# Issuing the adds and the next tokens ahead of the next expert's weights

### What is the reference?

```
logits = clip(xf @ Wr); top_v, top_i = top_k(logits, 2)      # T = 8192 tokens, D = 256
top_p  = exp(top_v - max) / sum
pos    = place of the token in its expert's list; kept = pos < cap   # cap = 2560
xe     = the tokens of each expert, (8, cap, 256)
h      = silu(xe @ W1) * (xe @ W3)                            # (8, cap, 1024)
ye     = h @ W2                                               # (8, cap, 256)
out[token] += top_p * kept * ye
return x + out
```

### Which lines change?

In a step of POOL in the expert stage, the choice of the weights' rows and their fetch move from behind the table's fetch to the end of the step, behind the adds and the token fetches.

```diff
@@ -801,12 +801,12 @@
                     if exists(s, 2):
                         pick_group(s + 2, j + 2)
                         fetch_table(s + 2, j + 2)
-                        pick_weight(s + 2, j + 2)
-                        fetch_weights(s + 2, j + 2)
                     if exists(s, -1):
                         add(s - 1, j - 1)
                     if exists(s, 2):
                         fetch_tokens(s + 2, j + 2)
+                        pick_weight(s + 2, j + 2)
+                        fetch_weights(s + 2, j + 2)
```

### What does the profiler show before the change?

How to read it: one execution, slowest core, us unless ns; L and a number is a source line. 1 busy time by engine, 2 the same in 40 slices (tenths; PEclk the granted TensorE clock), 3 DMA queues, 4 the chain that set the end, 5 groups by cost and what they waited for, 6 DMA issues and landing times.

```text
span 2088.7 us, 42860 instructions
## 1 busy us (share of the span) xinstructions
PE 1979.5 (95%) x14078; PEld 1634.4 (78%) x14078; DVE 1425.2 (68%) x3233; ACT 1122.7 (54%) x2011; POOL 878.2 (42%) x797
## 2 busy tenths in 40 slices
PE   5799999999999998489999999999999999999997
PEld 4576767777777776379898898988989889898896
DVE  6787888888888887456565665656666566665662
ACT  2465666666666666245454554545545455554552
POOL 3233333434433342244454444544445444464532
PEclk8899999999999999699999999999999999999998
DMA  3466555666665564124343141341415314134131
GB/s 108 130 136 129 141 132 128 138 131 137 143 138 136 129 138 120 65 98 147 87 157 87 27 149 28 102 149 30 149 26 163 88 27 147 24 100 144 26 87 20
DMA packets 144738, 221.46 MB, mean 106 GB/s; under 512 B 28471, under 2 KB 124348, under 8 KB 141408
## 3 DMA queue, kind: packets, MB, share of 16 engines
q1 hardware_dynamic: 106768, 110.23, 22.6%
q0 software_dynamic: 37840, 109.54, 18.9%
HBM read 223.69 MB, written 59.94 MB: 136 GB/s over the span
## 4 chain that ended last, share of the span: by engine, by line
PE 87%; DVE 4%; DMA 3%; issue 2%; SPq 2%; ACT 1%; POOL 0%; DVEq 0%; POOLq 0%; ACTq 0%
PE bank L1687 14%; PE bank L1688 13%; PE bank L1689 13%; PE bank L2010 6%; PE bank L2009 6%; PE bank L2008 6%; PE bank L1693 6%; PE bank L1745 5%; PE bank L1757 5%; PE bank L1728 5%; DMA kst<-parts_rows 2%; PE bank L1682 2%; PE bank L1793 1%; PE bank L1950 1%; SPq L526 1%
## 5 line engine op out<-in xcount | busy, mean ns | idle before, releaser
L1474 DVE TENSOR_TENSOR hid<-sg,bank 128x512 f32<-128x512 f32 (+1 forms) x306 | 191.0, 624 | 418.1 <-PE bank L1689 377.9
L941 ACT ACTIVATE sg<-bank 128x512 f32<-128x512 f32 (+1 forms) x306 | 167.7, 548 | 493.1 <-PE bank L1689 491.6
L1687 PE MATMUL bank<-xeT_hi,w_lo 128*128 128x512 f32 (+1 forms) x1152 | 422.0, 366 | 4.3 <-DVE w_lo L1455 4.3
L1688 PE MATMUL bank<-xeT_lo,w_hi 128*128 128x512 f32 (+1 forms) x1152 | 421.5, 366 | 0.0
L1689 PE MATMUL bank<-xeT_hi,w_hi 128*128 128x512 f32 (+1 forms) x1152 | 420.7, 365 | 0.0
L866 ACT ACTIVATE probs<-bank 128x512 f32<-128x512 f32 x512 | 293.0, 602 | 182.3 <-PE bank L1745 157.6
L1179 DVE TENSOR_REDUCE mx<-bank 128x2 f32<-128x512 f32 x512 | 340.6, 685 | 25.7 <-PE bank L1728 12.7
L779 POOL DMA_INDIRECT out_x<-ye,tab x135 | 236.1, 1749 | 249.4 <-DVE ye L1493 216.8
L1455 DVE TENSOR_TENSOR w_lo<-w_raw,w_hi 128x1536 fp32r<-128x1536 f32 x180 | 315.1, 1752 | 13.2 <-ACT w_hi L923 13.0
L2008 PE MATMUL bank<-w_hi,hid_lo 128*128 128x256 f32 x1080 | 308.7, 286 | 0.4 <-DVE hid_lo L1482 0.3
L2010 PE MATMUL bank<-w_hi,hid_hi 128*128 128x256 f32 x1080 | 305.2, 283 | 0.0
(11 more groups left out here) (214 smaller groups left out, 3388.4 us busy)
## 6 DMA issues: line engine op xcount, KB each, us to landing
kst<-parts_rows SPq DMA_DIRECT2D x384, 64.0 KB, 2.4
parts_rows<-qparts SPq DMA_DIRECT2D x32, 384.0 KB, 3.1
parts_rows<-kparts SPq DMA_DIRECT2D x32, 384.0 KB, 2.6
qst<-parts_rows SPq DMA_DIRECT2D x64, 192.0 KB, 2.8
x_tok<-in_x SPq DMA_DIRECT2D x32, 256.0 KB, 5.2
out_x<-x_tok SPq DMA_DIRECT2D x32, 256.0 KB, 2.5
qst<-parts_rows SPq DMA_DIRECT2D x64, 128.0 KB, 2.9
y_rows<-y_tok SPq DMA_DIRECT2D x32, 256.0 KB, 2.1
```

What stands on the lines that cost most here:

```text
L1687: pe.matmul(dst, st_lo, mv_hi, start=start, stop=False)
L1688: pe.matmul(dst, st_hi, mv_lo, start=False, stop=False)
```

### What were the times without the change?

| | |
|---|---|
| median of 3 runs | 2087.0 us (2085.39 to 2090.87) |
| the profiled execution's own time | 2090.49 us |
| its span | 2088.7 us |
| mean granted clock of TensorE | 0.977 |
| TensorE busy | 1979.5 us, 95% |
| VectorE busy | 1425.2 us, 68% |
| ScalarE busy | 1122.7 us, 54% |
| POOL busy | 878.2 us, 42% |
| queue of the indirect DMAs | 109.54 MB, 18.9% of 16 engines |
| share of the chain that ended last: PE, DVE, DMA | 87%, 4%, 3% |

### What was predicted before the run?

TensorE was taken to bound the kernel where the change acts; the base of 2087.0 us plus 1.5 us for one late load gave 2088.5 us, with a range of 2084 to 2094 us.

### Faster or slower?

About level: a run takes 0.33% more time than it did.

The changed kernel takes 2097.24 us (2091.42 to 2101.74, 20 runs) against 2090.82 us (2085.39 to 2096.54, 20 runs) for the kernel before beside it: a ratio of 1.0033, 95% interval 1.0024 to 1.0041. It is 6.4 us slower by the medians. (With more runs the kernel before came out at 2090.82 us, not at the 2087.0 us of its first three.)

The account below looks back on a forecast made before the run.

Parts of the forecast that it names:

- the sum: Whole kernel: base of 2087.0 us plus 1.5 us for one late load, giving 2088.5 us.
- the two loads in the last step of a group: Loads at 1384.25 and about 1910 go about 22.6 us later; first lands near 1418.2, in time by under 2 us.
- The statement that TensorE is saturated: Group of five steps: TensorE busy 131.06 of 132.00 us at clock 1.00, no engine waiting for a weight load.
- The one late load: 1-block step's fetch for the 2-block step: 22 us later, 5.5 us late for ScalarE, 1 to 3 us TensorE stall.
- the adds, issued ahead of the load, free nothing: POOL's adds in a step: putting them ahead gains nothing, as no engine waits for them to land.
- The strongest adverse way: Three late loads each stall TensorE, about 4 us each, giving 2099 us; chance of over 0.3% slower 0.08.

### Why was the prediction wrong?

- The forecast was 2088.5 us, within 0.3%, in a range of 2084 to 2094. Measured were 2097.24 us beside 2090.82 us for the kernel before, 0.33% slower. Of the miss of 8.7 us, 3.8 lie in the base, which three runs had put at 2087.0 us; the rest is a cost that the sum did not hold.
- **The main cause is the load that meets the loop's back edge**, the jump from the end of the hardware loop's body to its start. I compare the traces by stretches, the times between the first transposes of one step's tokens and the next. The change moves the fetch of 3 MB at the end of step 19 from 1384 us to 1413 us (5 us of this is the offset between the two traces at that point), and it is still under way when TensorE's program takes the back edge of its hardware loop at 1420 us. TensorE then idles for 4.10 us where it idled 0.94, and the clock falls to its lower level for the first matmuls behind. The two stretches take 3.17 + 1.45 = 4.62 us more. With the edge moved to a place with no load, the same load at the same place of the work cost TensorE nothing (14.20 and 29.69 us, no idle time); with the load put back and the edge left, the loss was gone too (15.37 and 29.80 us). Both are needed, edge and load. This is read from one trace for each kernel; the timed runs of these kernels (2103.06 and 2103.05 us) are no faster than that of a kernel that keeps the loss (2102.77 us), so they neither confirm it nor speak against it.
- What TensorE waits for at the edge is most likely its instructions, but this is argued and not shown. Packets of the two instruction queues run there in both kernels, alone before and between weight packets after, where the DMA engines are 91% busy. The first of them starts 3.15 us later than before, measured from the last transposes ahead, and from it to TensorE's restart 2.85 us pass before and 2.87 us after: the whole delay lies ahead of the first packet. The Trainium skill, "Runtime: NRT & Kernel Launch", section "Instruction fetch mechanics", says that a taken branch to a page that isn't loaded forces a DMA fetch of it before execution goes on; the 0.73 to 1.33 us of idle time at every unloaded edge agree with that. The Trainium skill, "DMA: Bandwidth & Descriptors", section "Queues, rings and completion order", says that an engine alternates between its queues by whole packets. A weight packet holds an engine for some 0.9 us here (18 packets in 1 us on 16 engines that are all busy), so by that rule alone an instruction packet would wait for about 0.9 us (an estimate), and the trace has 3.15 us. What holds the first packet for the rest stays open, and that the packets are TensorE's own the trace doesn't say.
- The step that failed is the one on the two loads in the last step of a group. It had the first land near 1418.2, ahead of its first use at 1419.94 by the clock of the kernel before ("in time, by less than 2 us"), and so put both at no cost. The first of them is the load at the back edge, and it costs TensorE 4.62 us. What the step left out is that a load in flight takes the DMA engines from whoever else needs them; it asked only when the load lands and when ScalarE wants it. On ScalarE too it held only in part. The load of 1413 was not waited for in the changed kernel, where TensorE's stall had put off its first use; with the edge moved away, ScalarE waited 0.99 us for it. For the second (at 1943) it waited 1.00 us. Neither wait cost TensorE anything: both stretches are 14.20 us. The second load is a control in itself: it is as late against the work, but there the program leaves the loop and takes no back edge, and TensorE loses nothing.
- The statement that TensorE is saturated was read too quickly. It was busy for 131.06 of 132.00 us in a window of one group, and the missing 0.94 us was the one idle time at the loop's edge. The change stretched it to 4.10 us.
- The one late load that the prediction counted, of the 1-block step, was sized right. Expected were 5.5 us on ScalarE and 1 to 3 us on TensorE, at one place; measured were 5.83 and 1.55 us (1.04 us in the traces of two other kernels that keep it). With the old order in the 1-block steps alone that stretch was 21.74 us, as in the kernel before.
- That the adds, issued ahead of the load, free nothing held: no stretch became shorter by more than 0.03 us.
- The strongest adverse way named late loads that stall TensorE. It gave a time near the measured one (2099) for a reason that did not act, so its closeness is luck. Of the two loads that it named, one was late by 1.0 us in the changed kernel and the other was not waited for, and neither stalled TensorE by being late.
- The start of the stage is 1.88 us longer in the changed kernel's trace. Its first stretch varied from 17.74 to 18.20 us and its second from 24.35 to 25.77 us over six kernels, and the three others with the changed order at the start had 24.56 to 24.94, the one other with the old order 24.87. It follows no edit; I put it down to chance, which is not shown. Without it the traces give 4.62 + 1.55 = 6.17 us, beside the 6.4 us of the medians; the traced execution of the changed kernel was itself 2.6 us above its median, so part of that closeness may be luck.

### What carries over to other kernels?

When a bulk transfer is moved in time, ask not only whether it lands before its use, but what else needs the DMA engines in its new window; the back edges of hardware loops are such a place, and in the profile they look like a short idle time of about 1 us released by "issue", at the same place of every turn. In this kernel the loss in the trace went both when the load was put clear of the edge and when the edge was put where no load ran. An engine that is busy for 99% of a window has its last per cent somewhere: find that place first, because a change can make it longer: here 0.94 us became 4.10.

### What was not expected of the hardware?

- An edge of the hardware loop costs TensorE 0.9 to 1.5 us with quiet DMA engines (15.08 to 15.56 us for 14.20 at the two old places, 15.79 and 15.82 for 14.33 at the new one), and 4.3 us (18.46 and 18.48 for 14.20) with 3 MB in flight. The instruction packets there keep their spacing to TensorE's restart (2.85 and 2.87 us from the first); it is the first that starts 3.15 us late.
- An idle time of 4.10 us is paid a second time by the clock: it was granted at 0.50 and 0.71 in the two windows behind, which cost 1.45 us in one kernel and 2.2 us (31.96 for 29.79) in another with the same idle time. Behind an idle time of 0.94 us it stayed at 1.00. The Trainium skill, "TensorE: Matmul & The Clock Gate", Part 1, describes a gate that halves the clock of a TensorE that has been idle; the windows here agree, and show that one stall of 4.10 us in the middle of saturated work sets it off.
- The expert stage repeated to 0.05 us in 36 of its 44 stretches over all six kernels, while whole runs differ by 10 us and more. A loss of a few tenths of a per cent could be placed by comparing marks, though the timed intervals of the experiments did not resolve it.
